# One place in TensorE's program: the newest chunk's transposes and mask products ahead of the feed-forward's down products

### What is the reference?

```python
allowed = (adj > 0) | (jnp.swapaxes(adj, 1, 2) > 0) | eye
q, k, v = jnp.split(x @ Wqkv.T + bqkv, 3, axis=-1)
...
scores = jnp.where(allowed[:, None], scores, -jnp.inf)
ctx = jnp.einsum('bhqk,bhkd->bhqd', jax.nn.softmax(scores, axis=-1), v)
x = _layernorm(x + ctx @ Wo.T + bo, ln1_g, ln1_b)
ff = jax.nn.relu(x @ W1.T + b1) @ W2.T + b2
x = _layernorm(x + ff, ln2_g, ln2_b)
```

### What does the change do?

TensorE does the block of stage D (transposes of `xn`, products that build the mask in `pS1`) before the block of stage F (the feed-forward's down products into `pB0`), with the same waits on each. Nothing else moves: the products, the waits, the buffers and the other engines' programs stay as they are.

```diff
                         pe.matmul(up_bank["H"][k], shared_W1[:, k, :], xTb[:, :], start=True, stop=True).then_inc(TH.sem, 1)
+                if D:
+                    if H:
+                        pe.wait_ge(AH.sem, AH.at(h, "gelu2"))
+                    pe.wait_ge(AD.sem, AD.at(d, "xn"))
+                    turn(pT, xn[:, :, :].rearrange("p q f -> p (q f)"), TD)
+                    pe.wait_ge(VD.sem, VD.at(d, "mk"))
+                    pe.matmul(pS1, identb[:, :], mkb, start=True, stop=False, skip_group_check=True)
+                    pe.matmul(pS1, identb[:, :], identb[:, :].unsqueeze(1).broadcast_to([P, Q, P]), start=False, stop=False, skip_group_check=True)
+                    for q in qs:
+                        m = pe.matmul(pS1[:, q * P:(q + 1) * P], mkb[:, q * P:(q + 1) * P], identb[:, :], start=False, stop=True, skip_group_check=True)
+                    m.then_inc(TD.sem, 1)
                 if F:
                     if H:
                         pe.wait_ge(VF.sem, VF.at(h, "gexp"))
...
                     m.then_inc(TF.sem, 1)
-                if D:
...
-                    m.then_inc(TD.sem, 1)
                 if E:
```

More of the change, by code:

```diff
@@ L1189, in iteration @@
                         pe.matmul(up_bank["H"][k], shared_W1[:, k, :], xTb[:, :], start=True, stop=True).then_inc(TH.sem, 1)
[L1190 to L1199, removed]
                 if D:
@@ L1210, in iteration @@
                     m.then_inc(TD.sem, 1)
+                if F:
+                    if H:
+                        pe.wait_ge(VF.sem, VF.at(h, "gexp"))
+                    rows_bias(pB0, 1)
+                    for k in range(FC):
+                        pe.wait_ge(AF.sem, AF.at(f_, f"relu{k}"))
+                        for q in qs:
+                            m = pe.matmul(pB0[:, q * P:(q + 1) * P], ffh[k][:, q * P:(q + 1) * P], w["a_W2"][:, k, :],
+                                          start=False, stop=(k == FC - 1), skip_group_check=True)
+                    m.then_inc(TF.sem, 1)
                 if E:
```

### What does the profiler show before the change?

How to read it: one execution, slowest core, us unless ns; L and a number is a source line. 1 busy time by engine, 2 the same in 40 slices (tenths; PEclk the granted TensorE clock), 3 DMA queues, 4 the chain that set the end, 5 groups by cost and what they waited for, 6 DMA issues and landing times.

```text
span 5746.4 us, 110435 instructions
## 1 busy us (share of the span) xinstructions
PE 4268.4 (74%) x26415; PEld 3008.6 (52%) x26416; DVE 3657.8 (64%) x10334; ACT 2149.5 (37%) x4451; POOL 2933.2 (51%) x2874
## 2 busy tenths in 40 slices
PE   1777777776257888887888888888888887239993
PEld 1555555554134555555555555555555555127772
DVE  8898878876446676666766667666676665202223
ACT  1545555554112333333333333333333334114441
POOL 0000000000477777777777777777767735755552
PEclk8878888887556667777677777777767777669997
DMA  3010000100633333333333333333333322244447
GB/s 110 30 37 35 30 28 28 37 28 32 102 57 64 60 67 59 60 67 61 66 58 60 67 62 65 58 58 65 60 65 58 58 55 68 83 111 142 139 137 228
DMA packets 503237, 395.76 MB, mean 69 GB/s; under 512 B 176382, under 2 KB 404494, under 8 KB 502174
## 3 DMA queue, kind: packets, MB, share of 16 engines
q0 software_dynamic: 91136, 67.31, 11.9%
q1 hardware_dynamic: 273630, 184.58, 11.3%
q10 hardware_dynamic: 137920, 137.36, 8.6%
HBM read 263.68 MB, written 96.50 MB: 63 GB/s over the span
## 4 chain that ended last, share of the span: by engine, by line
PE 46%; DVE 24%; issue 11%; POOL 6%; ACT 5%; DMA 4%; DVEq 2%; SPq 1%; ACTq 1%; POOLq 0%
PE p L1324 4%; DVE spare L1365 4%; PE pS L1122 4%; POOL spare L623 3%; PE pS L966 3%; POOL xslot L632 3%; PE p L1087 3%; PE p L1134 2%; PE psG L1317 2%; PE pS L1317 2%; PE pS L1189 2%; PE p L978 2%; PE psG L1070 2%; PE p L1250 2%; PE p L1197 2%
## 5 line engine op out<-in xcount | busy, mean ns | idle before, releaser
L623 POOL DMA_INDIRECT spare<-node_rows,gidx x2304 | 2388.1, 1036 | 781.1 <-issue 670.9
L1365 DVE TENSOR_TENSOR spare<-spare 128x2048 f32<-128x2048 f32 (+1 forms) x442 | 748.9, 1744 | 34.3 <-ACT spare L667 27.2
L608 POOL PARTITION_ALL_REDUCE gmall<-gmx x1 | 2.3, 2312 | 1413.2 <-DVE gmx L1544 1413.2
L1070 PE MATMUL psG<-dm,words 128*128 x6939 | 320.2, 170 | 268.9 <-DVE words L1628 199.9
L1070 PEld LDWEIGHTS psG<-dm,words 128*128 (+1 forms) x6939 | 289.9, 102 | 323.2 <-issue 301.1
L1134 PEld LDWEIGHTS p<-vext,spare 128*128 128x128 f32 x2048 | 388.0, 289 | 99.4 <-issue 98.8
L1134 PE MATMUL p<-vext,spare 128*128 128x17 f32 x2048 | 390.9, 339 | 58.0 <-issue 40.8
L643 POOL DMA_INDIRECT yrows<-big,small x288 | 282.8, 982 | 272.4 <-DVE sm L1879 200.1
L1087 PE MATMUL p<-spare,Og 128*128 x2304 | 378.2, 214 | 35.0 <-issue 19.7
L1623 DVE SCALAR_TENSOR_TENSOR Og<-ring_dst,pair_base,iota_rel 128x1152 bf16 x256 | 363.1, 1419 | 0.3 <-issue 0.3
L817 ACT ACTIVATE big<-pS,nmax 128x128 f32<-128x128 f32 x1024 | 277.0, 382 | 223.5 <-DVE nmax L1715 222.3
(11 more groups left out here) (418 smaller groups left out, 8961.4 us busy)
## 6 DMA issues: line engine op xcount, KB each, us to landing
spare<-dst_line ACTq DMA_DIRECT2D x259, 288.0 KB
spare<-in_m_W SPq DMA_DIRECT2D x148, 256.0 KB, 3.5
spare<-node_rows,gidx POOLq DMA_INDIRECT x2304
expert_rows<-yb SPq DMA_DIRECT2D x32, 1024.0 KB, 4.3
yb<-expert_rows ACTq DMA_DIRECT2D x32, 1024.0 KB
ring<-spare SPq DMA_DIRECT2D x256, 126.0 KB
ring<-xslot SPq DMA_DIRECT2D x74, 264.0 KB
spare<-yrows SPq DMA_DIRECT2D x32, 512.0 KB, 8.4
```

Source lines behind the costliest of these rows:

```text
L623: pool.indirect_dma_start(out=stage[:, h, 0, k, :], out_offset=None, in_=node_rows, in_offset=bass.IndirectOffsetOnAxis(ap=gidx[:, h, k:k ...
L1070: m = pe.matmul(d8[:, bass.ds(g % 2, 1), k * 8:(k + 1) * 8].rearrange("p o f -> p (o f)"), OT[:, bass.ds(g % 2, 1), k * P:(k + 1) * P].rea ...
L1365: m = vec.tensor_tensor(y[o], x[0], x[1], op)
```

### What were the times without the change?

| what | before |
|---|---|
| median of 3 runs | 5752.45 us |
| the profiled execution, its own time | 5748.12 us |
| its span in the profile | 5746.4 us |
| TensorE matmuls busy (PE) | 4268.4 us, 74% of the span |
| VectorE (DVE) | 3657.8 us, 64% |
| ScalarE (ACT) | 2149.5 us, 37% |
| GpSimd (POOL) | 2933.2 us, 51% |
| chain that ended last, by engine | PE 46%; DVE 24%; issue 11%; POOL 6%; ACT 5% |

### What was expected?

The prediction took TensorE as the limit where the change acts: 3.0 us of pause in 28 to 30 iterations, 84 to 90 us, added to 5752 us, made about 5840 us, with a range of 5795 to 5885 us.

### Faster or slower?

Run time went up by 2.2%.

The changed kernel takes 5877.26 us (median of 4 runs, 5870.50 to 5887.35) against 5753.57 us before (median of 4 runs, 5747.79 to 5758.56). The ratio is 1.0217, with a 95% interval of 1.0199 to 1.0235: 123.7 us slower.

The account below looks back on a forecast made before the run.

Parts of the forecast that it names:

- TensorE is the limit here, and a delay of it delays the iteration: From the feed-forward's bias product to the scores that release VectorE, the chain stays on TensorE; nothing there waits for another engine.
- 3.0 us of pause in 28 to 30 iterations, 84 to 90 us: TensorE, asking for xn at 3068.74 us, stands still until 3071.75 us, the down products following whole; a few end iterations may hide part.
- The clock is a risk and not a term: Down products behind the pause might run at the lower rate, losing up to 3.8 us more in an iteration.
- The evidence given for the clock: The same 27 products took 0.86 us in one place and 1.66 us in another of one iteration, making the clock uncertain.
- The way to the other side, a full clock for the products after 3074 us: The pause restores full rate to 4 us of products; 2 to 4 us back per iteration, near 5735 us; faster: chance 0.06.
- Nothing gives the time back: The mask and transposed xn end earlier but only release engines that TensorE doesn't wait for here, so no time returns.

### Why was the prediction right in direction and too low in size?

The main cause is one wait. The transposes of the newest chunk need xn, the normalised rows, which ScalarE finishes 3.2 to 3.3 us (means before and after) behind the end of the shared expert's up products on TensorE. Before the change the feed-forward's down products covered that time; after it TensorE stands still for 3.36 us in the mean (3.10 to 3.62 us in 24 iterations), and what runs behind the pause then runs partly at half the clock. Two runs show that it is this and not the order: with the changed order kept but the wait for xn taken away (the transposes read another tile, so that the attention gets another chunk's rows) the kernel took 5753.89 us against 5751.49 us before, and with the old order and only that wait added it took 5869.18 us, where the change takes 5877.26 us.

Point by point:

- *TensorE is the limit here, and a delay of it delays the iteration.* This held. The transposes of the context, the first work behind both blocks, came 5.56 us later behind the up products than before, the first maximum over the scores 4.88 us later, and the whole iteration grew from 102.30 to 106.82 us. 28 iterations of 4.52 us are 127 us; 123.7 us were measured.
- *3.0 us of pause in 28 to 30 iterations, 84 to 90 us.* The mechanism was right and the size nearly so. The pause of 3.0 us was read from one iteration of the kernel before, in which xn ended 3.00 us after the up products; over 24 iterations of that trace it is 3.00 to 3.33 us. In the changed kernel the pause stands behind the up products of 29 iterations. With the pause filled, but for 1.1 us in the mean, by products that nothing needs, so that the wait stays and the clock holds, the kernel took 5831.92 us, 80.4 us over the kernel before. That is this term by itself, a little less than forecast.
- *The clock is a risk and not a term.* This is the step that failed. The prediction named that the down products might run at the lower rate behind the pause, but priced that only as a bound, up to 3.8 us in an iteration, so that the likeliest time, 5840 us, held nothing of it. In the changed kernel the granted clock (1.00 stands for the full 2.4 GHz) was below full in the down products of 24 iterations out of 24, and in none of 24 before; they took 5.34 instead of 3.84 us. Against the kernel with the filled pause the down products lose 1.50 us and the transposes, mask and bias products ahead of them about 0.5 us (2.07 against 1.56 us from the first transpose to the first down product), while the next up products gain 0.62 us (5.72 against 6.34 us): 1.4 us net in an iteration, which is what the iterations differ by (106.82 against 105.42 us). In the totals it is 45 us, 5877.26 less 5831.92: the whole distance from 5840 to 5877 us, as the pause by itself came out lower than forecast.
- *The evidence given for the clock.* It was misread. The prediction took 27 small products that needed 0.86 us in one place and 1.66 us in another for the two levels of the clock. The stretches of the kernel before show the opposite, the quick ones at a granted clock of 0.50 and the slow ones at 1.00:

```profile
3058.90:3059.90 1.00, 0.97 (x30) 0.89 (x29) 0.96 (x4) 0.78 (x1) 0.69 (x2) 0.50 0.64 145
3074.38:3076.05 1.67, 1.66 (x34) 1.37 (x29) 1.50 (x2) 0.60 (x1) 1.06 (x3) 1.00 0.33 69
```

  Something else sets the rate of those products; no run here shows what. The row that bears on the point is that of the down products themselves, at a granted clock of 1.00 before, from which they could fall. That the named risk came true owes nothing to the rows given for it: there luck helped.
- *The way to the other side, a full clock for the products after 3074 us.* It could not come. In the kernel before, the first 1.67 us of those products already had a granted clock of 1.00, and the pause lowered the clock instead. Its sum did not hold either: 4 us of products at half the rate give back at most 2 us at the full one, not 2 to 4 us, and that is less than the pause costs.
- *Nothing gives the time back.* Nearly so. No wait further on shrank enough to hide the loss; the up products of the next iteration ran 0.75 us quicker than before (5.72 against 6.47 us, mean granted clock 0.65 against 0.57), which took a little off.

A run with ScalarE's two load issues put behind the write of xn shows how the two terms hang together: the pause fell from 3.36 to 2.35 us, the clock stayed full in the down products of 22 iterations out of 24, and the kernel took 5809.48 us, 68 us less than the change for 1.01 us less of pause. At which pause the clock of this kernel begins to fall was not tried further.

The Trainium skill, "TensorE: Matmul & The Clock Gate", Part 1, describes the clock in this way: "the default state is throttled, and activity releases the throttle." The runs here agree in both directions: a granted clock of 0.50 behind a pause of 3.25 us, and 1.00 where ten products filled most of the pause.

### What carries over to other kernels?

In an engine's fixed order, a block that waits for another engine belongs behind work whose operands are ready, even where the waiting block looks the more urgent one: the down products here were free cover for about 3.2 us in each of 29 iterations. Before two blocks change places, compare for each when its last operand is written with when the engine would ask for it, over two or three iterations. On TensorE price a new pause twice: once for its length, and once for the products behind it that may run at half the clock, here 80 and 45 us.

### What was not expected of the hardware?

- The granted clock fell mostly not in the pause but in the work that followed: in one iteration 1.00 in 3.25 us of standing still, then 0.50 in the first 2.57 us of down products. So it was in 16 of 24 iterations of the changed kernel; in the other 8 it fell 0.5 to 1.0 us before the pause ended. The rows that show the cost are in all of them those of the products behind the pause, not the one with the idle time.
- Products that nothing needs made the kernel 45 us faster than the same kernel without them (5831.92 against 5877.26 us).
- A pause of 2.35 us left the clock of the following down products alone in 22 iterations of 24, one of 3.36 us in none of 24 (means). A gain of 1.01 us in a wait was thus worth 2.48 us in an iteration. The length does not decide alone: in the two iterations in which the clock fell all the same the pause was 2.31 us, as short as any of that run, but there the clock had risen to the full level only 0.6 us ahead of the pause, and 1.7 to 2.3 us ahead of it in the other 22.
